# Scaling the outputs later in a half, filling the last early maxima unit by unit, and another order for the tail of a rotation–attention–SwiGLU kernel on one core

**Trace summary.** One profiled execution on the slowest core, in us unless ns is written; L12 is line 12 of the kernel. 1 busy time (PEld: TensorE's weight loads), 2 busy tenths in 40 slices (PEclk: granted clock), 3 DMA queues, 4 the chain that ended last, 5 costly groups with the idle time before them and its releaser, 6 DMA issues.

```text
span 560.1 us, 10872 instructions
## 1 busy us (share of the span) xinstructions
PE 537.0 (96%) x4270; PEld 300.2 (54%) x4270; DVE 391.7 (70%) x441; ACT 377.9 (67%) x744; POOL 151.6 (27%) x163
## 2 busy tenths in 40 slices
PE   7998989999997999999999999999898989999997
PEld 7776753333332333333333333334287878888886
DVE  4966669999997899999999999992442423121212
ACT  3647548999996798999999999997933423322222
POOL 4215620211203212001100001300638565432332
PEclk9999989999998899999999999999999999999999
DMA  5367583221551633442443341110100010010101
GB/s 212 114 166 140 199 210 45 69 70 30 108 107 44 128 66 73 89 69 55 80 65 71 63 75 36 31 41 12 41 30 10 1 39 1 1 39 0 39 0 39
DMA packets 24163, 37.96 MB, mean 68 GB/s; under 512 B 9192, under 2 KB 11368, under 8 KB 24104
## 3 DMA queue, kind: packets, MB, share of 16 engines
q1 hardware_dynamic: 22816, 32.55, 25.2%
q10 hardware_dynamic: 1296, 4.72, 3.1%
HBM read 21.97 MB, written 14.94 MB: 66 GB/s over the span
## 4 chain that ended last, share of the span: by engine, by line
PE 84%; DVE 4%; POOL 4%; ACT 3%; DMA 2%; issue 2%; SPq 1%; POOLq 0%; ACTq 0%; DVEq 0%
PE psum L1201 28%; PE psum L1218 27%; PE psum L1329 23%; ACT prob L882 2%; PE psum L1311 2%; DVE nmax L1021 1%; PE psum L1353 1%; DMA scr_sum<-inverses 1%; PE psum L1178 1%; PE psum L1268 1%; POOL yn_lo L647 1%; POOL at_lo L689 1%; DMA qc<-in_coef 1%; DVE x L1011 1%; POOL fw_lo L707 0%
## 5 line engine op out<-in xcount | busy, mean ns | idle before, releaser
L1021 DVE TENSOR_REDUCE nmax<-psum 128x1 f32<-128x1024 f32 x256 | 310.5, 1220 | 29.4 <-PE psum L1218 28.9
L882 ACT ACTIVATE prob<-psum 128x512 f32<-128x512 f32 x512 | 276.6, 601 | 34.8 <-PE psum L1311 11.4
L1218 PE MATMUL psum<-k_st,q_st 48*128 48x512 f32 x512 | 180.0, 448 | 3.5 <-DVE nmax L1021 2.7
L1311 PE MATMUL psum<-q_st,k_st 50*128 50x512 f32 x512 | 181.5, 448 | 0.0
L1329 PE MATMUL psum<-prob,v_sb 128*17 128x256 f32 (+1 forms) x1960 | 159.9, 398 | 3.5 <-ACT prob L882 1.7
L1218 PEld LDWEIGHTS psum<-k_st,q_st 48*128 48x128 f32 x512 | 73.0, 186 | 106.9 <-DVE nmax L1021 75.4
L1162 DVE TENSOR_TENSOR h_f<-psum,silu_g 128x512 f32<-128x512 f32 x32 | 22.1, 691 | 89.4 <-PE psum L1201 72.5
L1329 PEld LDWEIGHTS psum<-prob,v_sb 128*17 128x17 f32 x1960 | 33.4, 95 | 91.8 <-ACT prob L882 80.7
L1311 PEld LDWEIGHTS psum<-q_st,k_st 50*128 50x128 f32 x512 | 73.7, 186 | 6.6 <-ACT prob L882 6.3
L916 ACT ACTIVATE silu_g<-psum 128x512 f32<-128x512 f32 x32 | 19.1, 596 | 79.4 <-PE psum L1201 79.4
L741 POOL TENSOR_TENSOR h_lo<-h_f,h_hi 128x512 fp32r<-128x512 f32 x32 | 41.4, 1293 | 70.8 <-ACT h_hi L899 70.8
(11 more groups left out here) (116 smaller groups left out, 554.9 us busy)
## 6 DMA issues: line engine op xcount, KB each, us to landing
scr_qk<-qk_parts SPq DMA_DIRECT2D x16, 512.0 KB, 2.8
q_st<-scr_qk SPq DMA_DIRECT2D x42, 128.0 KB, 4.8
k_st<-scr_qk SPq DMA_DIRECT2D x42, 128.0 KB, 5.3
scr_o<-ot SPq DMA_DIRECT2D x16, 256.0 KB
f_raw<-in_ft ACTq DMA_DIRECT2D x6, 512.0 KB, 6.2
attn<-scr_o SPq DMA_DIRECT2D x64, 32.0 KB, 1.8
sums<-scr_sum SPq DMA_DIRECT2D x64, 32.0 KB, 1.8
x_t<-in_xt SPq DMA_DIRECT2D x3, 512.0 KB, 3.3
```

The lines of the kernel that those rows point to most:

```text
L882: nc.scalar.activation(prob[(GH * s + h) % PR][:, :], e_bank("S", s, h), ACT.Exp).then_inc(e_used, 1)
L1021: nc.vector.tensor_reduce(out=nmax[:, b, e, pair, t:t + 1], in_=slot, axis=AX.XY, op=ALU.max, negate=True).then_inc(max_used, 1)
L1218: return nc.tensor.matmul(max_slot(item)[:, half, :], q_st[g % SLOTS][rows, pair, lt * P:(lt + 1) * P], k_st[g % SLOTS][rows, pair, half * ...
L1311: nc.tensor.matmul(e_bank("S", s, i), k_st[g % SLOTS][rows, pair, kt * P:(kt + 1) * P], q_st[g % SLOTS][rows, pair, half * HALF:(half + 1) ...
```

**Timings so far.**

| | us |
|---|---|
| timed runs: median (lowest to highest) of 3 | 565.66 (563.67 to 570.97) |
| the profiled execution, whole | 561.95 |
| its span from first to last instruction | 560.1 |
| PE busy in the span | 537.0 |
| DVE, ACT, POOL busy | 391.7, 377.9, 151.6 |
| mean granted TensorE clock | 0.991 |

**Computes.**

```
x = x + rotate(x)                                   # one 256x256 map
x = x + attention(rmsnorm(x, t))                    # 16 heads of 16
x = x + (silu(n @ gate.T) * (n @ hid.T)) @ out.T    # n = rmsnorm(x, t), hidden 1024
rmsnorm(x, t) = g(t) * x / sqrt(mean(x*x) + 1e-6) + b(t)
```

**Patch.** Seven edits:

1. `normalise` in the loop stands at step 6 of its half in place of step 0, behind the split of the maxima.
2. The units 18 to 23 of the early maxima are filled unit by unit (`alone`): both matmuls of one unit, then both of the next, each unit waiting for its own slot.
3. The ring of PSUM banks starts at bank 7, so every early tile lies one bank lower; `WARM` is 13 and writes bank 6.
4. The last chunk's tokens are copied by ACT, behind its squares, and POOL takes their mean; the semaphore of that chunk's scaled tokens is its own.
5. DVE takes chunk 1's mean and copy at `SC` 1, behind chunk 0's split.
6. The tail's list is another: `DIV`, `SC`, `y_T`, `RES`, `CUT`, `INV` stand further apart among the `F`; `CUT` is in two halves and on DVE.
7. The gate product of block 0 is issued ahead of the loop's last `values`, into bank 0 (its hid product into bank 1); ACT's first silu waits for the last `values`.

```diff
-WARM = 11
+WARM = 13
+SERIAL = 3
-        ring, width = [0], [8]
+        ring, width = [7], [8]
...
-        fin = [("DIV", NG * NHALF - 2), ("F", 0), ("WO", 1, 0), ("WO", 1, 1), ("F", 1), ("SC", 1), ("F", 2), ("INV", NG * NHALF - 1),
-               ("y_T", 1, 0), ("y_T", 1, 1), ("CUT", 2), ("F", 3), ("RES", 1), ("F", 4), ("WO", 2, 0), ("WO", 2, 1),
...
+        fin = [("F", 0), ("WO", 1, 0), ("WO", 1, 1), ("F", 1), ("DIV", NG * NHALF - 2), ("SC", 1), ("F", 2), ("F", 3),
+               ("y_T", 1, 0), ("y_T", 1, 1), ("F", 4), ("RES", 1), ("CUT", 2, 0), ("F", 5), ("CUT", 2, 1),
+               ("INV", NG * NHALF - 1), ("F", 6), ("WO", 2, 0), ("WO", 2, 1), ("F", 7), ("SC", 2), ("F", 8),
+               ("DIV", NG * NHALF - 1), ("F", 9), ("y_T", 2, 0), ("y_T", 2, 1), ("F", 10), ("RES", 2), ("CUT", 3, 0),
...
@@ POOL
+            def mean_and_root(c):
+                pool.wait_ge(squares_done, CT * (c + 1))
+                t = slice(c * CT, (c + 1) * CT)
+                nc.gpsimd.tensor_scalar(ms[:, 0, t], sumsq[:, 0, t], 1.0 / D, NEPS, ALU.mult, ALU.add
+                                        ).then_inc(ms_ready, 1)
+                inverse_root(0, c)
...
-                if step % LT == 0 and step // LT - 2 in complete:
+                if step % LT == DIV_AT and step // LT - 2 in complete:
                     normalise(step // LT - 2)
@@ ACT
                     square_tokens(*rest)
+                    if rest[0] >= DVE_CHUNKS:
+                        copy_tokens(rest[0])
...
+                        if n == 0:
+                            act.wait_ge(pv_done, NSTEP)
@@ DVE
+            def split_outputs(c, kt):
+                dve.wait_ge(o_normed, normed_no[c, kt] + 1)
+                wait_filled(dve, "WO", c - 1, 1)
+                nc.vector.tensor_copy(at_hi[:, kt, :], raw_outputs(c, kt)).then_inc(at_hi_ready, 1)
+                dve.wait_ge(at_hi_ready, KT * c + kt + 1)
+                nc.vector.tensor_tensor(at_lo[:, kt, :], raw_outputs(c, kt), at_hi[:, kt, :].bitcast(f32),
+                                        ALU.subtract).then_inc(at_lo_ready, 1)
...
-                if what == "L0" and rest[0] < NCH - 1 or step == ("SC", NCH - 1):
+                if step in (("L0", 0), ("SC", 1), ("L0", 2)):
                     c = rest[0]
                     dve.wait_ge(squares_done, CT * (c + 1))
                     mean_squares(0, c)
                     copy_tokens(c)
@@ PE
+                alone = units[0] >= HU + LEAD - 2 * SERIAL
...
+                    if alone:
+                        scores_to_max(item, 0)
+                        scores_to_max(item, 1).then_inc(max_filled[unit(n)[1]], 1)
-                for half in range(2):
+                for half in range(0 if alone else 2):
...
+                    if s == NSTEP:
+                        wait_e_used(pe, "S", s - 2, 3)
+                        pe.wait_ge(v_used, len(by_vector))
+                        ffn_in(0, 0)
                     values(s - 1)
...
+                if n == 1:
+                    pe.wait_ge(o_copied, 2 * NG * NHALF)
```

More of the change, by code:

```diff
@@ L307, in build @@
                 n = step[1]
-                if n < len(ffn_units):
+                if n == 0:
+                    plan_tile(("gate", n), 0)
+                    plan_tile(("hid", n), 1)
+                elif n < len(ffn_units):
                     plan_ring(("gate", n))
@@ L661, in _ @@
             for step in prep:
-                if step[0] == "SC":
+                if step == ("SC", NCH - 1):
+                    mean_and_root(NCH - 1)
+                elif step[0] == "SC":
                     inverse_root(0, step[1])
@@ L762, in square_tokens, with copy_tokens @@
                         sum_squares(0, c * CT + 2 * pair + i, bank_of("L0", c, pair)[:, i * D:(i + 1) * D])
+            def copy_tokens(c):
+                for pair in range(2):
+                    t = c * CT + 2 * pair
+                    nc.scalar.activation(x1[:, t:t + 2, :], bank_of("L0", c, pair).rearrange("p (t d) -> p t d", t=2),
+                                         ACT.Copy).then_inc(free_sem("L0", c, pair), 1)
             def norm_affine(norm, c, kt):
@@ L827, in _ @@
                                                     scale=inv_rms[:, 0, n:n + 1])
-                    last.then_inc(xs_ready, 1)
+                    last.then_inc(xs_late_ready, 1)
                 elif what == "xs_T":
@@ L1074, in _ @@
                     copy_tokens(c)
-                elif step == ("QK", 0, 2):
+                if what == "L0":
+                    continue
+                if step == ("QK", 0, 2):
                     norm_coefficients(1)
@@ L1135, in _ @@
                     continue
-                if what in ("CUT", "DIV", "RES"):
+                if what == "CUT":
+                    split_outputs(*rest)
+                    continue
+                if what in ("DIV", "RES"):
                     continue
@@ L1335, in values, with ffn_in @@
                     last.then_inc(o_half_done, 1)
+            def ffn_in(n, w):
+                c, ht = ffn_units[n]
+                if n == 0 and w == 0:
+                    pe.wait_ge(fw_ready, len(fw_steps))
+                if ht == 0 and w == 0:
+                    pe.wait_ge(yn_lo_ready, KT * (c + 1))
+                name = ("gate", "hid")[w]
+                cols = slice(ht * P, (ht + 1) * P)
+                wait_bank(pe, name, n)
+                split_product(bank_of(name, n),
+                              [(fw_hi[:, w, kt, cols], fw_lo[:, w, kt, cols]) for kt in range(KT)],
+                              [(yn_hi[c][:, kt, :], yn_lo[c][:, kt, :]) for kt in range(KT)]
+                              ).then_inc(tile_filled, 1)
             pe.wait_ge(consts_ready, 1)
             for _ in range(WARM):
-                nc.tensor.matmul(psum[:, 7, 0:P], ident[:, :], ident[:, :], start=True, stop=True)
+                nc.tensor.matmul(psum[:, 6, 0:P], ident[:, :], ident[:, :], start=True, stop=True)
             for step in prep:
@@ L1457, in _ @@
                     pe.wait_ge(max_used, len(max_no))
[L1458 to L1470, removed]
+                if n == 1:
+                    pe.wait_ge(o_copied, 2 * NG * NHALF)
+                for w in range(2) if n < len(ffn_units) else []:
+                    if n or w:
+                        ffn_in(n, w)
                 if n >= OUT_LAG:
```

23 lines of the change are left out of this document (10 added, 13 removed).

**Forecast.** PE, busy 537 of 560 us, was the bound; only its idle time and waits of DVE, which paces the loop, could be won. Terms totalling 16.8 took 561.95 to 545.1; allowing for slower timed runs, forecast 546.5, range 542.5 to 551.5.

**Effect.** Run time went down by 2.9%.

The changed kernel takes **547.2 us** (median of four runs, 546.6 to 548.3), the kernel before, timed beside it, 564.7 (562.0 to 571.0): a ratio of 0.971, 95% interval 0.967 to 0.975. The forecast was 546.5, the range 542.5 to 551.5. The profiled execution took 547.42 with a span of 545.6, against 561.95 and 560.1 before: 14.5 less, where the sum had 16.8. So the time came out, but not by every step.

The account below looks back on a forecast made before the run.

Parts of the forecast that it names:

- Normalise at step 6: Loop: two long halves return to their 20.05 us pace, 5.9 us less, bounds 5.6 to 5.9.
- What is late next: Loop: weights' splits ahead of the maxima are at most 0.3 us late; usual landing leaves 1.2 spare.
- Chunk 1's copy: Preparation: moving 1.28 us of DVE copy later shortens PE's wait at the first products by 0.3, between nothing and 0.56.
- rival C: Tail: DVE and POOL slow each other or `h_f` is held, `h_lo` late; 2.2 to 4.8 come back; chance 0.09.
- Rotated banks: First maxima: PE's wait for bank 0 goes, 0.7 us; two more warm-up matmuls cost nothing.
- chunk 3: Preparation: copies on ACT and mean on POOL remove PE's waits of 1.09 and 0.59; 1.7 us, from 1.1.
- A gain above that is excluded, since these are all the waits here: Preparation, last chunk's copies and mean: the gain cannot exceed 1.7 us.
- Unit-by-unit fills: Last three pairs before the loop: second maximum starts earlier, 2.5 us, between 0.7 and 3.5.
- rival B: Last fills: PE bounds them with 2.0 us more work, a loss up to 2.0, 549.6 at worst; chance 0.07.
- Gate product: Loop's end: early issue fills PE's wait for the last exponential; 0.9 us, from nothing to 0.91.
- Tail: New order and split on DVE remove waits for scaled tokens and `h_lo`; 4.8 us, from 2.6.
- Rival A: Loop's start: clock still falls and the first half's maxima land too late for PE; 548 to 549; chance 0.14.

Follow-up runs that it names:

- run 1: Changed kernel with DVE's mean and copy of chunk 1 back ahead of chunk 0's split; median 546.2 us.
- run 2: Changed kernel with POOL's split of the output projection's weight moved behind chunk 2's inverse root, the copy left late; median 546.7 us.
- Run 5: Changed kernel with the ring of banks starting at bank 0 and 11 warm-up matmuls into bank 7, as before; median 547.2 us.
- run 6: Changed kernel with the last chunk's mean and copy on DVE again, POOL taking only the power; median 548.0 us.
- Run 11: Changed kernel with chunk 1's copy back, the output weight's split late, and group 1's Q and K stacks loaded behind chunk 1's last K store; median 549.0 us.
- run 10: Changed kernel with the new tail list but the split of scaled outputs on POOL, a half at a time; median 548.8 us.
- run 7: Changed kernel with units 18 to 23 filled in pairs as before; median 551.4 us, runs 547.91 to 553.17.
- run 9: Changed kernel with the old tail list and the split of scaled outputs on POOL, first gate product still early; median 555.2 us.

**Why the prediction came out, and where it was wrong.**

**Normalise at step 6: right.** 5.9 expected, 5.95 between the same reciprocals. The step "What is late next" was right too: the weights' splits are done 1.91 ahead, where it had 1.2. Undone it costs 7.3: the stall is 6.9 there, and 0.3 lie ahead of the loop's first reciprocal, within the scatter.

**Chunk 1's copy: wrong in sign.** The 0.3 at the first products came (0.56 to 0.24). The step that failed is "The same 1.3 us come back ahead of DVE's share of the first Q and K ... some tenths". It asked what stands behind the copy on DVE, and not what runs beside it on POOL: the four scalings moved from 19.28, ahead of POOL's two splits, into them. Runs 1 and 2 show it from both sides. The Trainium skill, "SBUF — State Buffer", Who interferes with whom, has the rule: DVE and POOL share a pair of ports, DVE's scalings among others can take it, and the other engine then stands for a whole instruction. The traces agree: a scaling of 128x256 takes 0.34 alone and up to 1.39 under POOL, while DVE's copy out of PSUM takes its usual 1.28 with POOL's split beside it (20.44 in run 1). The prediction used this rule for the tail alone (rival C). There it also holds (`at_lo` took 1.66 on DVE, 0.69 for the same shape at 18.49), but nothing waits for it.

**Rotated banks and chunk 3: waits gone, gain lost.** 0.7 and 1.7 were expected. Together with the copy they brought the loop's early maxima only 0.37 forward (70.88 to 70.51; 0.1 to 0.85 over the six traces with this preparation); the two new waits, 2.03, are most of the shortfall. Run 5 shows the banks' 0.7 to be worth about nothing, run 6 chunk 3's part about 1.1. The step that failed is "A gain above that is excluded, since these are all the waits here": it counted each wait that goes as a gain and did not ask what PE meets if it comes sooner. That is the store of chunk 0's last K part, which SP issues behind twelve loads of 128 KB for group 1. Run 11 moves the loads, and the wait goes. ACT already waited 1.1 for this store before (at 52.89), hidden from PE.

**Unit-by-unit fills: right**, 2.27 for 2.5, and the reason too: PE was idle at these fills (rival B out), and three waits of 2.7 together became 0.8. That the clock no longer falls there is true of most executions, not of all: it fell in run 10's trace, where the fills are the same, and cost 1.0. So the edit's worth is not one number: 0.7 against the old fill's run at clock 1.000, up to 6 against those at 0.991 (run 7).

**Gate product: right**, 0.8 of 0.9. **Tail: right**, no wait for `h_lo` is left. 6.3 came from the 14th reciprocal on, of which 0.8 is the gate product and 4.8 the waits. The other 0.7 lie in the same three blocks: from one silu to the next they take 5.81, 9.54 and 6.55 before, and the like blocks of the changed kernel 5.05, 7.17 and 4.18, that is 0.22 to 0.26 each beyond the waits of 0.54 and twice 2.11. So here a wait costs somewhat more than the idle time that its row shows. "DVE takes the splits" was hardly needed: with the new order it gives 0.8 (run 10).

**The long half, 0.66**, was in no step. It is there in the traces of all runs but run 6 (20.54 to 20.80), so none of the edits that the other runs undo is needed for it. In the 2.5 us behind the issue of the last send, packets of two instruction queues are read in all twelve traces that have the long half, of one queue in the two that have not (before and run 6); whether they delay the send was not tried, and stays open.

**The last step, from the sum to the forecast**, was wrong, and that the forecast lies only 0.7 from the median is in part luck. The stretches give 0.37 + 2.27 + 0.2 + 5.95 − 0.66 + 0.8 + 5.5 = 14.4 of the 14.5; the preparation and the long half lost 3.0 against the sum, and the tail's 0.7 more made up for little of it. The sum was 2.3 short (545.1 for 547.4), and I added 1.4 because timed runs lay above the profiled one. That distance goes with the clock: in the 30 runs of before beside the experiments the time goes from 560.0 at a mean granted clock of 0.994 to 562 at 0.991, 565 at 0.985 and 568 at 0.979. The changed kernel waits less where it fell, its four runs lie within 1.7 at 0.996 to 1.000, and the profiled one is 0.2 above their median, so the 1.4 had no ground; without it the forecast would have been 2.1 below the median, still in the range. The gain over the medians is 17.5, three more than between the traces. Rival A named the mechanism and gave it 0.14; run 10 shows its clock at work, run 11 its late send, on a kernel that comes earlier still.

**What to carry to other kernels.**

When a DVE instruction between SBUF and SBUF moves, look at what POOL does at its new place, not only at DVE's list. A wait that goes on the way to a transfer is worth only what the transfer allows: find the next store or load that is set by a queue, and sum the gains up to there. And if a kernel's runs scatter with the granted clock, read a change at a place where the clock falls over several runs; one trace gives one of the outcomes.

**What the hardware showed that I had not expected.**

The same wait does not always bring the clock down. Two waits of 2.1 us in the tail left it at 1.00 in the trace of before, and were followed by 0.83 over 10 us in run 9. Three waits of 0.9 ahead of the loop were followed by 0.50 in the traces of before and of run 7, and in one of run 7's four runs the mean clock was 1.000. Waits of 0.8 together left it at 1.00 in the trace of the changed kernel and were followed by 0.50 in that of run 10. So a wait of PE of 2.1 cost about that in one execution and about 3.8 (2.1 and the 1.7 of lost clock) in another.

POOL pays for the port as well: its residual add takes 2.85 with DVE's split beside it and 2.40 without (run 10).
